# Sixteen element-wise additions of the first stage move from VectorE to GpSimd

## What was changed

The function `dt_sum` moves, with the same operands, waits and increments, from VectorE's program to GpSimd's. In the unit loop GpSimd issues it behind its halo copies and the low half of the weights, and ahead of the product of the last chunk. For the last chunk the four additions follow one another at the end of GpSimd's program.

```diff
--- before.py
+++ after.py
@@ -556,12 +556,6 @@
                         v.scalar_tensor_tensor(ab[:, k % 2, w % J, :], mx[:, k % 2, w % J, :], -2.0, pre[:, :],
                                                ALU.mult, ALU.add).then_inc(f_nab, 1)
 
-                    def dt_sum(c, g):
-                        k = c * G + g
-                        v.wait_ge(f_ln, LEAD + k + 1)
-                        v.tensor_tensor(mx[:, k % 2, :, :], mx[:, k % 2, :, :], ab[:, k % 2, :, :], ALU.add
-                                        ).then_inc(f_dt, 1)
-
                     def low_low(r):
                         m, c = divmod(r, C)
                         v.wait_ge(f_lh, LEAD + r + 1)
@@ -590,8 +584,6 @@
                         c, q = place(u)
                         if u >= 2:
                             silu(u - 2)
-                        for dc, g in dt_ready(u - 2):
-                            dt_sum(dc, g)
                         if c >= 1 and q == 2:
                             ssm_out(c - 1)
                         if c < C - 1:
@@ -638,9 +630,6 @@
                         negative(C - 1, w)
                         if w in (6, 10, 14):
                             low_low(4 + (w - 2) // 4)
-                        if w in (5, 9, 13):
-                            dt_sum(C - 1, w // 4 - 1)
-                    dt_sum(C - 1, G - 1)
 
                 @block.gpsimd
                 def _(pool):
@@ -648,6 +637,12 @@
                         pool.wait_ge(f_hi, LEAD + w + 1)
                         pool.tensor_tensor(ww[:, w % 3, 1, :], wraw[:, w % 2, :], ww[:, w % 3, 0, :], ALU.subtract
                                            ).then_inc(f_lo, 1)
+
+                    def dt_sum(c, g):
+                        k = c * G + g
+                        pool.wait_ge(f_ln, LEAD + k + 1)
+                        pool.tensor_tensor(mx[:, k % 2, :, :], mx[:, k % 2, :, :], ab[:, k % 2, :, :], ALU.add
+                                           ).then_inc(f_dt, 1)
 
                     for w in range(2):
                         weight_low(w)
@@ -665,10 +660,14 @@
                                              ).then_inc(f_hl, 1)
                         if u + 2 < DT:
                             weight_low(u + 2)
+                        for dc, g in dt_ready(u - 2):
+                            dt_sum(dc, g)
                         if c == C - 1 and q < 12 and q % 3 == 1:
                             g = q // 3
                             pool.wait_ge(f_ru, LEAD + 48 * g + 32)
                             pool.tensor_tensor(reload[1], reload[0], reload[1], ALU.mult).then_inc(f_du, 1)
+                    for g in range(G):
+                        dt_sum(C - 1, g)
 
                 @block.tensor
                 def _(pe):
```

## The computation

```python
proj = hidden_states @ W_in.T                  # (1, 2048, 1024) @ (1024, 4096)
x, gate = (proj[..., :D_IN], proj[..., D_IN:])
xpad = jnp.pad(x, ((0, 0), (K - 1, 0), (0, 0)))
xc = conv_b
for j in range(K):
    xc = xc + conv_w[:, j] * xpad[:, j:j + L, :]
x = jax.nn.silu(xc)
ssm = x @ W_x.T
ts, Bm, Cm = (ssm[..., :R], ssm[..., R:R + N], ssm[..., R + N:])
ts = rms_forward(ts)
...
dt = jax.nn.softplus(ts @ W_dt.T + b_dt)       # (1, 2048, 2048)
...                                            # scan over time, gate, W_out, feed-forward
```

## The kernel as it stood

| | |
|---|---|
| time, median of 3 runs | 2856.96 us (2855.09 to 2857.16) |
| profiled execution: own time, span | 2855.09 us, 2853.3 us |
| busy: PE, DVE, ACT, POOL | 2720.6, 2402.9, 1617.8, 1960.5 us |
| addition L562, all 16 | 38.1 us busy, 2282 to 3718 ns, starts from 198.5 to 567.5 us |
| POOL product L671, x4 (128x2048 f32) | 4507 to 4770 ns |
| DVE ysum L1373 (one operand from PSUM), second stage, x721 | mean 732 ns |
| DVE xc L500, x64, min, median, max | 531, 546, 4096 ns |
| PE waits for DVE or ACT between 60 and 500 us | 5.6 us in all, the last at 128.3 us |

### Profiler output for the unedited kernel

How to read it: one execution, slowest core, us unless ns; L and a number is a source line. 1 busy time by engine, 2 the same in 40 slices (tenths; PEclk the granted TensorE clock), 3 DMA queues, 4 the chain that set the end, 5 groups by cost and what they waited for, 6 DMA issues and landing times.

```text
span 2853.3 us, 42617 instructions
## 1 busy us (share of the span) xinstructions
PE 2720.6 (95%) x15428; PEld 1571.8 (55%) x15428; DVE 2402.9 (84%) x2802; ACT 1617.8 (57%) x2703; POOL 1960.5 (69%) x970
## 2 busy tenths in 40 slices
PE   6999999769999999999999999988999999999999
PEld 3555555335555555555555555556666666556544
DVE  5977776669999998888888888897999999999910
ACT  4555645556666666767777767664455555545400
POOL 2301121078899998889898979797888888899711
PEclk9999999989999999999999999999999999999999
DMA  7655475164555545444545444654555546766441
GB/s 231 198 167 185 133 258 186 67 203 151 167 180 164 192 126 156 125 157 126 157 131 159 129 141 133 190 179 131 138 143 129 154 118 163 260 166 185 139 127 56
DMA packets 337761, 449.26 MB, mean 157 GB/s; under 512 B 170608, under 2 KB 180080, under 8 KB 333136
## 3 DMA queue, kind: packets, MB, share of 16 engines
q1 hardware_dynamic: 337552, 446.54, 51.4%
HBM read 312.56 MB, written 133.91 MB: 156 GB/s over the span
## 4 chain that ended last, share of the span: by engine, by line
PE 47%; DVE 18%; issue 7%; DMA 4%; POOL 2%; ACT 2%; SPq 1%; DVEq 0%; POOLq 0%; ACTq 0%
PE bank L1621 10%; DVE inj L1355 9%; PE turned L1551 9%; PE bank L1593 8%; PE bank L1595 8%; PE bank L1669 6%; DVE ysum L1373 6%; PE back L1635 2%; DMA h_s<-work 2%; POOL inj L1493 1%; DVE work L1409 1%; PE bank L1604 1%; DMA work<-in_wout 1%; PE back L1562 1%; DMA gs_s<-work 1%
## 5 line engine op out<-in xcount | busy, mean ns | idle before, releaser
L1493 POOL TENSOR_TENSOR inj<-dub,bb 128x2048 f32<-128x2048 f32 x256 | 1161.0, 4536 | 357.5 <-PE turned L1551 240.3
L1355 DVE TENSOR_TENSOR_SCAN inj<-decay,carry,inj 128x512 f32<-128x512 f32 x1024 | 1283.6, 1269 | 31.2 <-POOL inj L1493 17.7
L1208 ACT ACTIVATE decay<-dtb,aneg 128x512 f32<-128x512 f32 x1024 | 704.7, 688 | 697.7 <-DVE inj L1355 691.8
L1551 PE MATMUL turned<-ident,inj 128*128 128x128 f32 x4096 | 626.6, 276 | 37.6 <-DVE inj L1355 25.0
L1551 PEld LDWEIGHTS turned<-ident,inj 128*128 128x128 f32 x4096 | 502.8, 142 | 251.1 <-DVE inj L1355 78.0
L1373 DVE SCALAR_TENSOR_TENSOR ysum<-turned,cT,ysum 128x512 f32<-128x512 f32 x721 | 527.7, 732 | 114.6 <-PE turned L1551 113.4
L1593 PE MATMUL bank<-xx,work 128*128 128x512 f16 x1408 | 533.7, 379 | 0.9 <-ACT work L1221 0.9
L1595 PE MATMUL bank<-xx,work 128*128 128x512 f16 x1408 | 533.7, 379 | 0.0
L1574 PE MATMUL bank<-xx,work 128*128 128x512 f16 x1536 | 375.1, 381 | 34.9 <-POOL work L1471 34.9
L695 PE MATMUL main<-xx,ww 128*128 128x512 f16 x1536 | 346.0, 382 | 3.6 <-DVE xx L492 1.5
L1508 POOL TENSOR_TENSOR ysum<-ysum,work 128x512 f32<-128x512 f32 x239 | 305.3, 1277 | 10.5 <-ACT work L1246 10.5
(11 more groups left out here) (131 smaller groups left out, 2853.5 us busy)
## 6 DMA issues: line engine op xcount, KB each, us to landing
bb<-bt_s SPq DMA_DIRECT2D x128, 512.0 KB, 5.7
ww<-w_s SPq DMA_DIRECT2D x48, 512.0 KB, 3.9
work<-in_gu_q SPq DMA_DIRECT2D x88, 256.0 KB, 3.4
h_s<-work SPq DMA_DIRECT2D x88, 256.0 KB, 3.9
u_s<-ub SPq DMA_DIRECT2D x64, 256.0 KB, 4.3
dt_s<-mx SPq DMA_DIRECT2D x16, 1024.0 KB, 4.5
dtb<-dt_s SPq DMA_DIRECT2D x32, 512.0 KB, 8.8
gs_s<-work SPq DMA_DIRECT2D x64, 256.0 KB, 5.8
```

The costliest lines, as they stand in the source:

```text
L1208: act.activation(decay[j % 2][:, :], dtb[:, step % 2, j, :], ACT.Exp, scale=aneg[:, step % G * J + j, n:n + 1]).then_inc(s_dec, 1)
L1355: v.tensor_tensor_scan(inj[:, s % RING, j, :], decay[j % 2][:, :], inj[:, s % RING, j, :], carry[:, step % G * J + j, n:n + 1], ALU.mult, ...
L1493: pool.tensor_tensor(inj[:, e % RING, :, :], dub[:, step % 2, :, :], bb[:, e % 8:e % 8 + 1, :].broadcast_to([P, J, T]), ALU.mult).then_inc ...
L1551: mm = pe.transpose(turned[t % 2][:, j * P:(j + 1) * P], inj[:, s % RING, j, t * P:(t + 1) * P], ident[:, :])
```

## Measured

New time over old: 1.0061, so slower.

The changed kernel takes 2875.12 us in the median of 5 runs (2868.39 to 2875.34) against 2855.87 us before: 1.0061 times as long, with a 95% interval of 1.0050 to 1.0074, about 17.4 us. The ratio goes by 14 runs of the changed kernel (2868.39 to 2876.32 us), so it says a little less than the 19.3 us between the two medians. The forecast had been 2857.6 us and no change.

A forecast was written before the change was run, and what follows sets the result against it. TensorE was taken to bound the first 574 us; the twelve loop additions counted nothing, the stage's end +2.2 - 1.7 = +0.5 us, with small stalls +0.6 us, giving 2857.6 us, between 2855.0 and 2862.0.

The forecast's parts named there:

- No gain from relieving VectorE: First 574 us: TensorE sets the pace, 70.00 of 70 us busy, so taking 36.6 us of additions off VectorE gains nothing.
- The hold: Unit loop: each moved addition on GpSimd can cost VectorE's convolution up to 4.5 us of waiting instead of 2.3 us of work.
- The end of the stage: Behind the loop: last addition 2.2 us longer, last Ln ends 1.7 us earlier, no holds on PSUM-reading operations; +0.5 us.
- The slack: Unit loop: TensorE reads VectorE's results some 7 us later, so the twelve moved additions bring neither gain nor loss.
- strongest rival: Loop holds pile up; TensorE waits half of 12 x 2.2 us, plus 2.2 us at end; about 2872 us (slower: 0.11).

## Review

### Why the prediction was wrong

The twelve moved additions of the unit loop come in three sets of four, one set in each chunk of 16 units after the first; the four additions of the last chunk run behind the loop. The prediction said four things: TensorE bounds the loop, so taking the additions off VectorE gains nothing; a running GpSimd addition holds VectorE's convolution for up to 4.5 us; TensorE reads VectorE's results some 7 us later, so these holds cost nothing; and the end of the stage becomes 0.5 us longer. It forecast 2857.6 us, and 2875.12 us was measured.

**No gain from relieving VectorE: right.** With the loop's twelve additions left out altogether the kernel took 2854.93 us, against 2855.42 us of the kernel before beside it.

**The hold: right in kind and size.** In the loop the convolution steps grew by 38.4 us (96.6 to 135.0 us) and the first steps by 8.8 us (26.4 to 35.2 us), 47.2 us for the eleven additions of that stretch, 4.3 us each. Beside a single addition three steps took 6.59 us where they take 2.33 us alone. That it is a hold between two readers was shown by filling the same tiles instead of adding: GpSimd was then busy 3.6 us at the same places, the steps fell back to 96.6 us, and the kernel took 2855.77 us. The Trainium skill, "SBUF — State Buffer", section "SBUF: two separate sides", says that VectorE and GpSimd share one pair of ports, which the instruction that starts first keeps to its end, and that VectorE's operations with two SBUF inputs are held only against a GpSimd operation that reads SBUF. The trace agrees for these steps: 4.3 us beside the addition, 2.33 us for three of them beside the fill, as alone.

**The end of the stage: right.** With only the four additions behind the loop on GpSimd, block 14's first VectorE operation started at 558.26 us (558.2 had been forecast), the last Ln 1.60 us earlier (1.7 forecast), the last addition took 4.49 instead of 2.29 us, and the next stage began 0.64 us later (0.5 forecast); the kernel took 2855.74 us. The operations there read one operand from PSUM and were not held: `-|z|` (L556) took 0.69 us beside GpSimd's additions and without them.

**The slack: wrong, and this is the step that failed.** The forecast took one unit's length, some 7 us, as the reserve between VectorE and TensorE, saw that TensorE did not stop behind GpSimd's four old products, and so put all twelve additions at nothing. They cost 16.7 us. Three things were amiss.

1. The reserve was too large. In the kernel before, SiLU block 47 is ready at 386.59 us and TensorE takes it at 390.71 us: 4.1 us. At these units TensorE has no step-size products to do, and a unit takes it 6.0 us. Where a chunk begins (unit 48) it is less still, as TensorE also waits there for VectorE to copy out the sums of the chunk before.

```profile
380.10 2.29 DVE L562 TENSOR_TENSOR mx<-mx,ab 128x2048 f32<-128x2048 f32 x1 [3.41 <-ACT ab L397]
...
382.31 0.54 DVE L500 TENSOR_SCALAR xc<-xp,cw,cb 128x512 f32<-128x512 f32 x1
...
385.90 0.69 DVE L512 SCALAR_TENSOR_TENSOR ub<-eb,xc 128x512 f32<-128x512 f32 x1 [0.69 <-ACT eb L365]
...
390.71 1.03 PE L706 MATMUL ssm<-wx_sb,ub 128*128 128x96 f32 x8
```

2. The reserve belongs to a ring, not to one engine. ScalarE evicts, VectorE convolves, ScalarE takes the tanh, and only then evicts the next unit; Exp and Ln stand in the same ring. A hold of the convolution passes through ScalarE (its longest wait for the convolution rose from 6.7 to 10.2 us) and comes back as a late start. What the ring has left over shows as the time that it waits for TensorE: from 180 to 500 us it was 31.9 us in 15 waits, and it fell to 17.7 us in 10. With no additions in the loop it was 50.3 us in 27.
3. The addition had been cheaper for the ring than its duration. VectorE sat idle until Ln ended, and its 2.29 us ran partly beside ScalarE's next eviction: it delayed the convolution from 380.55 to 382.31 us, 1.8 us. GpSimd takes up the addition only behind two small copies (391.49 us, Ln over at 390.42 us), when the convolution has just begun, and holds it 4.3 us. By this place, an estimate of the net price is 4.3 - 1.8 = 2.5 us for each addition, not nothing.

ScalarE's waits for TensorE's products and for the convolution, before and after, from 180 to 500 us (us in total, times, longest), show points 2 and 3:

```profile
ACT eb L365 <- DVE xc L504: 75.5, 35, 6.7
ACT xp L359 <- PE main L695: 31.9, 15, 4.6
```

```profile
ACT eb L365 <- DVE xc L504: 109.5, 35, 10.2
ACT xp L359 <- PE main L694: 17.7, 10, 2.6
```

**Main cause.** GpSimd's additions hold VectorE's two-operand convolution steps for 4.3 us each. VectorE and ScalarE fall behind over the four additions of a set, and when they have used up the reserve of about 4 us, TensorE waits. With all twelve on GpSimd they came to the eighth addition 3.9 us late against TensorE, and TensorE lost 16.7 us in the loop: 4.2 us at the third and fourth addition of the first set, 11.1 us at those of the second, 1.3 us at the second addition of the third. Fewer holds cost less than their share: with only the third addition of each set on GpSimd 0 us (ratio 0.9999), with only the fourth 3.4 us, with the first two 5.1 us, with the first, second and fourth 12.9 us, with all 17.4 us.

**The largest part, 9.4 us, falls where the eighth addition and GpSimd's old product (L671, 128x2048) follow one another** (units 47 and 48). Three convolution steps took 10.86 us there and TensorE waited 6.50 us. Behind that wait its granted clock was 0.50 (1.2 GHz), where it had been 1.00: the `W_x` product took 2.03 instead of 1.03 us and its next 24 matmuls 7.11 instead of 5.34 us. But it is not that meeting by itself. With only the fourth addition of each set on GpSimd, and the two engines on time, the eighth addition held one convolution (from 381.51 us) and the product the next (from 390.03 us): the kernel lost 3.4 us, and the clock stayed at 1.00 there. And with the eighth addition alone back on VectorE, the SiLU step still came 0.03 us after the product's start, was held by it, and the kernel took 2869.88 us.

The prediction had named this course (holds piling up behind one another, the meeting with the product, about 2872 us) as its strongest rival, and its size was close. In part that was luck: it charged all twelve additions alike with half of 2.2 us, and 2.2 us for the end, where the loss sat in three places and the end cost 0.6 us; and it had the third addition of the last chunk meet a product, where the eighth addition did, and in the last chunk the second (467.65 us, the product at 472.12 us). It gave it too little weight because it looked for TensorE's waits behind the old products, four single holds with 20 us between them, and found none. Single holds say nothing of a train of them.

What stays open: how much of the 17.4 us is the lateness, how much the product and how much the clock, and how the loss divides between the sets in other runs. A trace shows one execution, and the changed kernel's 14 runs spread over 8 us (2868.39 to 2876.32), which would fit a SiLU step that comes now just before and now just after the product; this was not measured.

### What to carry to other kernels

Before moving an operation from VectorE to GpSimd, look at which VectorE operations will run beside it: those with two SBUF operands stood still here until GpSimd's reading operation was over, so the engine that was to be relieved can lose more (4.3 us here) than it gives up (2.3 us). Measure the reserve in the loop itself, as the time that the ring of engines waits for the bounding one at the tightest units, and charge it with the whole train of holds before it can recover, not with one. A forecast that finds nothing to gain and a contention whose cost is "covered" should give the slower side more than a tenth.

### What the runs showed of the hardware

- VectorE's first convolution step, of one SBUF operand, which takes 0.55 us alone, was held even beside GpSimd's fills, which write only: it took 3.36 us beside two fills of 1.81 us, where the two-operand steps beside such fills went at full speed.

```profile
450.74 1.81 POOL L645 MEMSET ab<- 128x2048 f32 x1 [9.77 <-ACT ab L397]
451.20 3.36 DVE L500 TENSOR_SCALAR xc<-xp,cw,cb 128x512 f32<-128x512 f32 x1 [3.92 <-ACT xp L359]
452.48 1.81 POOL L646 MEMSET mx<- 128x2048 f32 x1
```

- The hold works both ways: in the kernel before, GpSimd's halo copy of 0.19 us took 1.82 us when it started beside VectorE's addition, and ended with it.

```profile
237.67 2.29 DVE L562 TENSOR_TENSOR mx<-mx,ab 128x2048 f32<-128x2048 f32 x1 [3.22 <-ACT ab L397]
238.18 1.82 POOL L659 COPY halo<-xp 128x3 f32<-128x3 f32 x1 [7.44 <-ACT xp L359]
```

- A fill of 128x2048 in float32 takes GpSimd 1.80 us, an addition of that size 4.51 us, and VectorE's addition 2.29 us.
